# Graph network on one core: the first layer's matmul of the next superblock moved ahead of the current superblock's sums on TensorE

**Trace summary.** How to read it: one execution, slowest core, us unless ns; L and a number is a source line. 1 busy time by engine, 2 the same in 40 slices (tenths; PEclk the granted TensorE clock), 3 DMA queues, 4 the chain that set the end, 5 groups by cost and what they waited for, 6 DMA issues and landing times.

```text
span 5015.4 us, 125092 instructions
## 1 busy us (share of the span) xinstructions
PE 4835.1 (96%) x41816; PEld 4067.1 (81%) x41817; DVE 4437.7 (88%) x6732; ACT 3319.3 (66%) x5283; POOL 3675.9 (73%) x3879
## 2 busy tenths in 40 slices
PE   6999999999999999999859999999999999999997
PEld 4788888888888888888648888888888888888885
DVE  8888888888888888888759999999999999999996
ACT  4667676667676666776536666767667676676763
POOL 7777777777777777777657777777777777777773
PEclk9999999999999999999979999999999999999998
DMA  6121212121212121212111111111111112111110
GB/s 165 46 66 46 66 46 66 46 66 46 66 46 65 46 66 46 66 46 66 31 51 55 41 53 55 39 55 39 55 47 47 55 39 55 39 55 51 44 48 17
DMA packets 193534, 269.20 MB, mean 54 GB/s; under 512 B 93601, under 2 KB 161796, under 8 KB 180065
## 3 DMA queue, kind: packets, MB, share of 16 engines
q1 hardware_dynamic: 62353, 223.38, 13.2%
q0 software_dynamic: 123584, 31.88, 6.2%
q10 hardware_dynamic: 7026, 6.21, 0.5%
HBM read 201.25 MB, written 54.94 MB: 51 GB/s over the span
## 4 chain that ended last, share of the span: by engine, by line
PE 84%; POOL 5%; issue 5%; DVE 3%; DMA 2%; DVEq 0%; POOLq 0%; ACT 0%; ACTq 0%; SPq 0%
PE ps_all L793 53%; PE ps_all L805 9%; PE ps_all L795 9%; POOL xg L598 5%; PE ps_all L828 4%; PE ps_all L780 4%; PE ps_all L849 2%; DMA xg<-in_x,idx 1%; PE ps_all L835 1%; PE ps_all L819 1%; DVE fan L1184 1%; DVE shared L1222 1%; DVE xg L1230 0%; DMA acc_all<-in_dst_rows 0%; DMA stat_all<-low_d 0%
## 5 line engine op out<-in xcount | busy, mean ns | idle before, releaser
L793 PE MATMUL ps_all<-parts,src_hot 128*128 128x448 f32 x14400 | 3445.3, 375 | 8.4 <-DVEq L1108 7.1
L793 PEld LDWEIGHTS ps_all<-parts,src_hot 128*128 128x128 f32 x14400 | 2688.6, 189 | 306.3 <-issue 71.9
L598 POOL DMA_INDIRECT xg<-in_x,idx x1979 | 1879.2, 950 | 612.8 <-issue 572.7
L598 POOL DMA_INDIRECT xg<-h_rows,idx x1883 | 1781.7, 946 | 626.3 <-issue 525.4
L667 ACT ACTIVATE src_hot<-keys,neg_key 128x384 fp32r<-128x384 int16 (+1 forms) x3072 | 1680.6, 619 | 806.0 <-PE ps_all L795 797.1
L1222 DVE TENSOR_TENSOR shared<-ps_all,at_hot 128x448 f32<-128x448 f32 x2400 | 1386.6, 617 | 202.2 <-PE ps_all L795 179.2
L1184 DVE TENSOR_TENSOR fan<-xg,ps_all 128x1280 f32<-128x1280 f32 x784 | 1159.9, 1480 | 188.1 <-DMA xg<-in_x,idx 73.6
L1230 DVE TENSOR_REDUCE xg<-shared 128x48 f32<-128x1344 f32 (+1 forms) x768 | 1237.6, 1611 | 81.7 <-DVE shared L1222 3.3
L671 ACT ACTIVATE src_hot<-src_hot 128x1536 fp32r<-128x1536 f32 (+1 forms) x768 | 1184.8, 1543 | 74.4 <-ACT src_hot L667 8.2
L795 PE MATMUL ps_all<-parts,src_hot 128*128 128x448 f32 x2400 | 877.1, 365 | 0.0
L805 PE MATMUL ps_all<-fan,h_sb 128*32 128x160 f32 x12544 | 593.6, 307 | 97.5 <-DVE fan L1184 94.8
(11 more groups left out here) (135 smaller groups left out, 1306.6 us busy)
## 6 DMA issues: line engine op xcount, KB each, us to landing
keys<-key_d SPq DMA_DIRECT2D x96, 832.0 KB
h_d<-h_sb SPq DMA_DIRECT2D x49, 1056.0 KB
h_sb<-h_d SPq DMA_DIRECT2D x49, 1056.0 KB
xg<-in_x,idx POOLq DMA_INDIRECT x1979, 2.3
xg<-h_rows,idx POOLq DMA_INDIRECT x1883, 2.3
ef<-in_ef_t SPq DMA_DIRECT2D x49, 420.0 KB
acc_all<-agg_t SPq DMA_DIRECT2D x1, 3161.0 KB
idx<-in_src_tiles SPq DMA_DIRECT2D x98, 32.0 KB
```

Source lines behind the costliest of these rows:

```text
L598: pool.indirect_dma_start(out=xg[:, buf, at, 0:C], out_offset=None, in_=rows_of, in_offset=bass.IndirectOffsetOnAxis(ap=idx[:, buf, at:at ...
L793: pe.matmul(ps_g[j], src_hot[k % 2][:, kb, j * P:(j + 1) * P], parts[:, m * WHOLE + kb, :], start=(kb == 0 and m == 0), stop=False)
```

**Old kernel.**

| | before |
|---|---|
| time, median of 3 runs | 5017.15 us (5015.1 to 5017.6) |
| the profiled execution: its time, its span | 5017.6 us, 5015.4 us |
| PE (TensorE matmul) busy | 4835.1 us, 96% |
| PEld (TensorE weight load) busy | 4067.1 us, 81% |
| DVE (VectorE) busy | 4437.7 us, 88% |
| ACT (ScalarE) busy | 3319.3 us, 66% |
| POOL (GpSimd) busy | 3675.9 us, 73% |
| share of the chain that ended last: PE, POOL, issue | 84%, 5%, 5% |
| L780 PE (`hidden`) | 283.3 us, x784 |
| L805 PE (`products`) | 593.6 us, x12544 |

**Task.**

```python
w = relu(edgefeats @ fnet_w1 + fnet_b1) @ fnet_w2 + fnet_b2
W = w.reshape(-1, nc, nc)
for _ in range(2):
    xj = hx[edge_src]
    m = jnp.einsum('ei,eio->eo', xj, W)
    agg = segment_sum(m, edge_dst, num_segments=n_nodes) * inv_deg[:, None]
    hx = _gru_cell(agg, hx, gru_w_ih, gru_w_hh, gru_b_ih, gru_b_hh)
return layernorm(x + hx)
```

**Modification.** In each of the 8 steps of a superblock of the first pass, TensorE now calls `hidden` right behind `products`, ahead of own sums, aggregate, turn and scatter; before, it called it behind them and ahead of `gather_rows`. In steps 1, 3 and 7 nothing stands between the two places. Nothing else is changed.

```diff
                     for k in range(HPS):
                         products(sup, buf, k)
+                        if rnd == 0 and not is_last(i):
+                            hidden(rnd, i + par, 1 - par, sup + 1, k)
                         if not is_first(i, par):
                             if k == 0:
                                 pe.wait_ge(s_super, sup)
@@ -901,8 +903,6 @@
                             if not is_first(i, par):
                                 pe.wait_ge(s_add, sup * BPS)
                             own_sums(rnd, sup, buf, 0)
-                        if rnd == 0 and not is_last(i):
-                            hidden(rnd, i + par, 1 - par, sup + 1, k)
                         if not is_last(i):
                             if is_first(i, par) and k == 0:
                                 pe.wait_ge(s_parts, rnd + 1)
```

**Forecast.** The prediction took GpSimd's gathers to bound the first pass by a hair over TensorE. TensorE's added 57 us less 36 us idle gave +21 us, plus a few us not absorbed: 5040 us expected, range 5026 to 5066.

**After the run.** The edit cost 0.53% of the run time.

The changed kernel takes 5044.62 us (median of 4 runs, 5039.53 to 5047.11) against 5017.38 us (4 runs, 5015.10 to 5020.56): 27 us more, ratio 1.0053 (95% interval 1.0042 to 1.0065).

The account below looks back on a forecast made before the run.

Parts of the forecast that it names:

- nothing is removed: First pass: the change removes no work, only moves one 128x264 matmul pair and with it TensorE's changes of tile shape.
- TensorE's cost: First pass: changes of tile shape cost TensorE 1.2 us in each of 48 superblocks, 57 us in all.
- the own sums' lost overlap: Step 0, on TensorE: behind hidden the own sums lose their overlapped start, 0.13 us of that step's +0.43 us.
- The two scatter steps: Steps 4 and 5: scatter already stands between two changes of shape and gets one more, +0.17 us each.
- GpSimd held the pace by a hair: First pass: GpSimd's gathers, 1.25 us each, need about 2370 of 2380 us; TensorE is busy for 2344 us.
- the change hands the pace to TensorE: First pass: once its idle time is used up, TensorE sets the pace, after +21 us.
- all 36 us of TensorE's idle time: First pass: TensorE has about 36 us idle to give, which absorb part of the 57 us.
- The rival: Shape changes after hidden cost half as much, idle time absorbs all, time stays at 5018 us; chance of same 0.13.
- a later aggregate would not matter to ScalarE and VectorE: Step 0: ScalarE gets relu's input earlier and the aggregate 0.6 us later; both have slack.

**Why the prediction was right.**

The main cause of the 27 us: the moved matmul keeps its length, but its neighbours on TensorE now have other tile shapes, and the matmul behind such a change starts later: 0.64 us after hidden instead of 0.35. It costs TensorE 1.08 us in each superblock of the first pass (50.36 us instead of 49.28), all of it in the steps in which hidden changed places with a narrower matmul, but for 0.03 us. With three of forty gathers left out of each superblock on GpSimd, so that TensorE sets the pace in both orders, the move costs 50.2 us (4990.44 to 5040.68 us). With all gathers it costs 27 us (5017.38 to 5044.62), since TensorE then had some 23 us of waiting for GpSimd that the longer work fills.

Point by point:

- That nothing is removed and the changes of tile shape are all that the move adds: borne out as far as the traces go. In the step where hidden changes places with a matmul of its own 128-wide shape the time stays within 0.03 us; the steps with narrower neighbours take 0.19 to 0.33 us more. No run changed a tile shape alone. The Trainium skill, TensorEngine Tiling (Array Packing), Key Properties, has it as a rule that a change of the tiling mode, not of the tile alone, drains TensorE. The trace agrees in that the narrow own sums start 0.64 us after hidden, 0.07 us before its end.
- TensorE's cost, forecast as 1.2 us a superblock and 57 us in all: near, measured 1.08 and 50. The term for the own sums' lost overlap was wrong: 0.13 us were charged for it in steps 0 and 6, the two with own sums behind the products, but the own sums take 0.40 us up to their follower either way (0.41 before), and the two steps lose 0.33 and 0.30 us, not 0.43 and 0.44. The two scatter steps lose slightly more than the 0.17 us forecast, 0.19 and 0.23: with only their matmuls moved, a superblock takes 0.43 us more for the two.
- That GpSimd held the pace by a hair in the first pass (1.25 us for each of 40 gathers, 50.0 us, against 49.28 us of TensorE), and that the change hands the pace to TensorE: right for the pass as a whole, but not for each superblock. In the kernel before, 34 of 47 superblocks took TensorE's own 49.28 us. By the two times above GpSimd lost 0.75 us to TensorE in each, out of a lead (from the start of a step's last gather to its products) of at least 16.4 us in the third superblock, and TensorE had to wait for gathers only where that lead had run down to about 7 us, and in the last superblock. In the changed kernel, at 50.36 us, the lead stays at 16.5 us or more. GpSimd's waits for the products rose from 39.5 to 85.4 us in the same 2380 us, and leaving out three gathers is worth 27 us in the old order and 4 us in the new.
- That all 36 us of TensorE's idle time in the first pass could be given: too much. In 47 superblocks TensorE idled 26.4 us in the kernel before; with three gathers left out it still idles 16.7 us there, and in the changed kernel 14.0. That part was not waiting for gathers. What the change got back is 50 - 27 = 23 us. The two misses, a cost 7 us too high and an idle time 13 us too large, pull opposite ways: it is partly luck that the sum, 21 us and a few more, 23 in the forecast, came near the 27 measured.
- Where the idle time lay: only in part spread over the pass. In the trace, 11 us come back in the last superblock, where TensorE has no gathers of its own and waited for GpSimd's (37.89 us before, 26.89 after, as GpSimd now enters it with 16.5 us of lead instead of 7.4). The forecast did not name this.
- The rival, that the changes of shape cost half as much and vanish in the idle time: the runs exclude it for the whole move. Moving only the two scatter steps' matmuls, 0.43 us a superblock, comes close to it, and still costs 6.6 us (ratio interval 1.0003 to 1.0022); why that much of it shows is open.
- That a later aggregate would not matter to ScalarE and VectorE: nothing contradicts it, though it comes 0.74 us later behind the products and not 0.6. With gathers left out the span grows by 48.5 us, and 47 superblocks times TensorE's own 1.08 us are 51; little room is left for another cost.

**What to carry to other kernels.**

Group matmuls by tile shape: a short full-width matmul is cheapest beside another full-width one, and its price in a bad place is read off the starts in the timeline, from one products to the next. Here six changes more in a superblock cost 1.08 us, 0.18 us each on average. Before costing a change on the busiest engine, compare the engines' needs for one period of the loop (here 50.0 us of GpSimd against 49.28 us of TensorE): the first part of an added cost disappears in the gap between them, so parts tried alone look cheaper than they are together. Where the slower engine may run ahead, most periods still show the other one's pace, and the gap is paid late: ask how far the lead has run down, and look at the last period. To see a change's real cost on one engine, relieve the other one first.

**What was not expected of the hardware.**

- Two 128x64 memsets, each followed by a drain, in each of GpSimd's steps between gathers: the memsets take 0.17 and 0.15 us, but a superblock goes from about 50 to 71 us, 2.6 us for each step, and the kernel from 5017.5 to 6066.6 us. Most of the idle time lies behind the drains (1.49 and 0.78 us in one step).
- In that kernel TensorE waited for spread rows 322 times in 47 superblocks of the first pass, 643.4 us in all, and the granted clock averages 0.928 over the execution, against 0.985 to 0.987 in the kernels without the load.
